# Running the row maxima of an attention unit eleven steps ahead of its scores in place of twelve

**Profiler page.** The page is one execution under the profiler, slowest core; times in us unless marked ns, Lnnn a source line. Parts: engine busy times, 40 slices in busy tenths (PEclk is TensorE's granted clock), DMA queues, the critical chain, the costliest instruction groups (busy, mean ns, idle before and its releaser), DMA issues.

```text
span 1177.2 us, 27562 instructions
## 1 busy us (share of the span) xinstructions
PE 1119.9 (95%) x9484; PEld 454.4 (39%) x9484; DVE 1011.4 (86%) x3100; ACT 886.4 (75%) x1700; POOL 761.5 (65%) x934
## 2 busy tenths in 40 slices
PE   3889999999999999999999999999999999999996
PEld 2323333434334343434334343433434343344433
DVE  7879989998999888998889989998889988988823
ACT  3348878787877878777777878778787777878774
POOL 3235746497747958389474977479582995748662
PEclk9979999999999999999999999999999999999999
DMA  6151052402541143411525025411534115240101
GB/s 180 57 149 33 10 133 93 110 17 86 141 128 39 33 127 111 115 31 34 151 91 121 16 89 139 128 39 33 142 96 116 31 35 150 74 102 20 55 2 54
DMA packets 69359, 97.49 MB, mean 83 GB/s; under 512 B 16478, under 2 KB 42468, under 8 KB 69220
## 3 DMA queue, kind: packets, MB, share of 16 engines
q1 hardware_dynamic: 69182, 95.72, 29.9%
q10 hardware_dynamic: 38, 0.01, 0.0%
HBM read 52.76 MB, written 34.47 MB: 74 GB/s over the span
## 4 chain that ended last, share of the span: by engine, by line
PE 60%; POOL 14%; DVE 8%; issue 6%; DMA 5%; ACT 4%; SPq 2%; POOLq 0%; DVEq 0%; ACTq 0%
PE ring L935 26%; PE acc L926 15%; PE st L875 10%; PE ring L902 7%; POOL xn L582 3%; DVE ring L1299 2%; POOL hf L1647 2%; ACT pexp L1132 2%; POOL pexp L1617 2%; DVE mx_s L1303 1%; DMA k_st<-parts_scratch 1%; POOL yn L1666 1%; DMA parts_scratch<-parts 1%; POOL so L1686 1%; POOL hT L1656 1%
## 5 line engine op out<-in xcount | busy, mean ns | idle before, releaser
L1132 ACT ACTIVATE pexp<-st 128x512 f32<-128x512 f32 x1152 | 622.7, 597 | 113.0 <-PE st L875 110.4
L1299 DVE CUSTOM_DVE_ANT_0 ring<-ring,tri 128x512 f32<-128x512 f32 (+3 forms) x1024 | 471.6, 521 | 22.3 <-PE ring L902 21.7
L1303 DVE TENSOR_REDUCE mx_s<-ring 128x1 f32<-128x512 f32 x512 | 327.6, 682 | 28.3 <-PE ring L902 26.5
L1617 POOL TENSOR_SCALAR_AFFINE_SELECT pexp<-pexp 128x512 f32<-128x512 f32 x256 | 158.0, 635 | 289.0 <-ACT pexp L1132 288.8
L926 PE MATMUL acc<-pexp,v_pad 128*17 128x512 f32 (+3 forms) x3072 | 304.5, 491 | 3.9 <-POOL pexp L1617 1.3
L902 PE MATMUL ring<-k_st,q_st 56*128 56x512 f16 (+5 forms) x1536 | 235.9, 326 | 9.5 <-ACT ups L1180 3.3
L875 PE MATMUL st<-q_st,k_st 58*128 58x512 f16 (+3 forms) x1536 | 235.5, 332 | 6.4 <-ACT pexp L1132 5.8
L875 PEld LDWEIGHTS st<-q_st,k_st 58*128 58x128 f16 x1536 | 62.2, 93 | 275.4 <-ACT pexp L1132 184.7
L1299 DVE DVE_READ_ACCUMULATOR2_ANT mx_s<- 128x1 f32 x1024 | 145.9, 142 | 0.0
L1647 POOL TENSOR_TENSOR hf<-ga,ups 128x512 f32<-128x512 f32 x96 | 122.0, 1272 | 7.0 <-issue 3.2
L926 PEld LDWEIGHTS acc<-pexp,v_pad 128*17 128x17 f32 x3072 | 61.8, 96 | 148.5 <-issue 128.1
(11 more groups left out here) (151 smaller groups left out, 1321.6 us busy)
## 6 DMA issues: line engine op xcount, KB each, us to landing
parts_scratch<-parts SPq DMA_DIRECT2D x32, 512.0 KB, 2.7
q_st<-parts_scratch SPq DMA_DIRECT2D x62, 192.0 KB, 4.7
k_st<-parts_scratch SPq DMA_DIRECT2D x62, 192.0 KB, 5.6
parts_scratch<-parts SPq DMA_DIRECT2D x32, 256.0 KB, 3.1
xo<-in_x SPq DMA_DIRECT2D x32, 256.0 KB, 3.0
out<-xo SPq DMA_DIRECT2D x32, 256.0 KB, 2.2
xn<-in_x SPq DMA_DIRECT2D x7, 1024.0 KB, 5.6
yn<-yT SPq DMA_DIRECT2D x224, 32.0 KB
```

Of the source, the lines that this page charges most:

```text
L1132: nc.scalar.activation(pexp[:, GH * (n % NSET) + j, :], st[:, (GH * n + j) % NST, :], ACT.Exp, scale=1.0 / (QK_SCALE * np.sqrt(D))).then_i ...
L1299: top_ = nc.vector.tensor_tensor_reduce(out=src, in0=src, in1=tri[:, CH - w:CH], scale=1.0, scalar=NEG, op0=ALU.add, op1=ALU.max, accum_ou ...
L1303: top_ = nc.vector.reduce_max(dst, src, AX.X)
L1617: nc.gpsimd.affine_select(out=t, in_=t, compare_op=ALU.is_ge, fill=0.0, base=0, pattern=[[0, GH], [1, P]], channel_multiplier=-1).then_inc ...
```

**Starting point.**

- median of 3 runs: 1179.24 us (1179.0 to 1180.19)
- profiled execution: 1179.21 us, span 1177.2 us
- TensorE (PE) busy: 1119.9 us, 95%
- VectorE (DVE) busy: 1011.4 us, 86%
- ScalarE (ACT) busy: 886.4 us, 75%
- GpSimd (POOL) busy: 761.5 us, 65%
- chain that ended last: PE 60%, POOL 14%, DVE 8%, issue 6%, DMA 5%, ACT 4%

**Reference program.**

```python
# x (8, 1024, 256); 16 heads of 16; hidden 768; weights of the MLP are int32, dequantised by 1/127
xn = layernorm(x)
# attention branch
q, k, v = split(xn @ W_attn + b_attn); q, k are turned by rope
att = softmax(where(causal, q @ k.T / 4, -inf))  # exact softmax: the row maximum is subtracted
s = (att @ v) @ W_proj + b_proj
# gated MLP branch
g = silu((silu(xn @ wg.T) * (xn @ wu.T)) @ wd.T)
out = x + s * g
```

**Modification.** The constant falls from 12 to 11. Every maxima item so stands one slot later against scores and tasks: the first of a unit go from slots 6, 15, 24 and 33 to 7, 16, 25 and 34, the last from slots 5, 14, 23 and 32 to 6, 15, 24 and 33. The prologue takes two items (one step) fewer, the last batch two more. The split of a unit, which stood behind the maxima of the first half of the slot before its MT, now stands behind those of the second half. The MT tasks keep their slots.

```diff
-LEAD = 12
+LEAD = 11
...
                     for half in range(2):
                         for m in maxima_at(kind, slot, half):
                             max_take(kind, i, m[1], m[2])
-                        if half == 0 and slot + 1 < SLOTS:
+                        if half == 1 and slot + 1 < SLOTS:
                             for t in tasks_at(kind, slot + 1):
                                 if t[0] == "MT":
                                     split_maxima(kind, i, t)
```

**Forecast.** TensorE was taken to set the body's pace, busy about 138 of 140 us. From 1179.2 us, minus 4 (operand load), minus 1 (ends), plus 0.3 (split) gave 1174.5 us, range 1168 to 1181 us.

**After the run.** The edit cost 0.63% of the run time.

The changed kernel takes 1185.85 us (median of 7 runs, 1183.38 to 1189.67) against 1179.24 us (7 runs, 1178.09 to 1180.64): 6.6 us or 0.63% slower, ratio 1.0063 with a 95% interval of 1.0045 to 1.0081. The times also spread more, over 6.3 us where before it was 2.6. The execution profiled after took 1188.24 us, so its trace shows somewhat more of the loss than the median has.

The account below looks back on a forecast made before the run.

Parts of the forecast that it names:

- VectorE's load is unchanged: In the body, some removed idle time passes on to ring waits on VectorE (14.8 us, 44 cases); so 4 of 6.4 us counted.
- TensorE's amount of work: In the body it does not change; only the 1.7 to 2.4 us per batch in which TensorE stands can be won.
- The operand load: At slot 24, first maxima of a batch no longer wait for the k_st DMA: up to 6.4 us back, 4 counted.
- The split: Moved behind the second half's maxima, before the transpose; it takes 0.218 us and costs little: 0.3 us lost over all.
- the strongest way to the other side: VectorE reaches the split late at 31 transposes, TensorE waits: 9 us more, 1188 us; slower by over 0.2% given 0.21.
- The two ends: Prologue loses one step of maxima, some 2.7 us of VectorE; last batch gains it, TensorE paying about 0.8: net 1 us less.

**Why the prediction was wrong.**

The forecast was 1174.5 us, faster; the kernel took 1185.85 us against 1179.24, slower. In what follows a slot is one of the 36 steps in which TensorE works through a batch, in two halves; a maxima item is a pair of matmuls in two banks of PSUM, of which VectorE takes the row maxima of a later unit; the ring is the four banks that these items and all other tasks use in turn. Lead 11 is the change, lead 12 the kernel before.

**The cause.** The slower time comes from the order in which kinds of maxima items meet the slots. Each item takes VectorE 1.29 us when it is one segment of 512 columns and 1.64 us when it is two of 384 and 128. The kernel before had a one-segment item in the first half of slots 7, 16 and 25, just ahead of a projection and the transposed maxima, where the ring of four banks is tight; one slot's shift put a two-segment item there. The bank comes free 0.35 us later, and the next half-slot of TensorE lengthens by as much: 8.4 us in sum over these slots of the eight batches. With the kernel of before and only the order of the items turned so that the same kinds meet the same slots as in the change, the kernel took 1184.99 us, 1.0051 times (1.0035 to 1.0068) the time of before: 5.7 us more, of the 6.6 us of the change, without any change of lead or split. With the change and the order turned back it took 1180.74 us, 5.1 us less than the changed kernel. With the change and only the one-segment and the two-segment item of a unit's first step swapped, it took 1181.29 us, 4.6 us less.

**The step that failed** is "VectorE's load is unchanged": the prediction took from the unchanged sum of VectorE's work (126 of 140 us) that the waits for the ring would not change. The work of each slot did. In a pipeline with four buffers what counts is the work within a few half-slots; the prediction named both kinds of maximum only as two rows of waits and gave neither a time. It also took from TensorE's 138 busy of 140 us that TensorE's amount of work, and so its busy time, would stay. The busy time itself stretches: two matmuls that overlap count once, and when the second waits for its bank, the pair takes 0.88 us in place of 0.53, some 0.77 of them counted as busy. The maxima's matmuls went from 235.9 to 245.8 us with the same mean of 326 ns. With the change and the order of items turned back they took 234.7 us, with the order alone changed 244.8 us.

**The operand load** was counted as 4 us won, out of a row of 6.4 us in 7 times, taken as the seven hand-overs to a next batch. That was a misreading: the row adds the waits of weight loads (3.8 us, 4 times) and of matmuls (2.5 us, 3 times) at the same four hand-overs. The wait did vanish, and slot 24 became 2.9 us shorter over the batches in each of the three traces with lead 11 and the rows of maxima still issued by SyncE, so the term was too large by 1.1 us even where nothing is lost behind it. Whether the gain lasts differs from one execution to the next. With the change and the halves of one step swapped it was kept in the trace: slots 26, 27 and 29 are 0.2 us longer. In the changed kernel's trace they are 3.8 us longer, and with the order of items turned back 8.5 us, for the most part in the seventh batch, where the whole chain of SyncE ran late: it issued the first load of k_st 13.9 and 14.2 us after the start of slot 20, against 12.3 us before and 10.4 us with the swapped halves. The rows of maxima stand behind it in the same queue, and TensorE, no longer stopped at slot 24, waited at slot 27 for 2.86 and 3.45 us. This is read from the traces, and it does not settle the typical time: with the order turned back the median is 1180.74 us, 1.0008 times (0.9998 to 1.0019) that of before, no gain that the measurement shows, but the profiled execution was 5.0 us above that median. Why the median shows no gain stays open. With the fourth unit's rows issued by ScalarE the kernel took 1199.63 us, as a 1 MB load now went ahead of them, so that run shows only that a delay of these rows holds up the start of the unit.

**The split** was counted as 0.3 us lost, and as the strongest way to the other side with 9 us. Moved alone it gave 1179.65 us, 1.0004 times (0.9995 to 1.0014): the small term was right, and the rival named for a slower time was not what made it slower. Before the next item VectorE had an idle moment of 0.24 us, into which the 0.22 us fits.

**The two ends** were counted as 1 us won. The first scores of the changed kernel start 2.8 us earlier (73.7 against 76.5 us), and 0.7 us of that is gone by the start of slot 5. But with only the split moved, which leaves the prologue as it was, they started 1.7 us earlier too, and 2.4 us were gone by then; in the other three kernels with lead 11, 0.3, 0.6 and 1.6 us were left. The last batch is 1.2 us longer. So the size of this term is not shown; no trace has more than 2.1 us of it.

**What to carry to other kernels.**

When work items of unequal cost are shifted against a table of tasks, compare them slot by slot: which item lands ahead of the slot whose buffers are tight, not whether the sums are equal. Here reordering the items alone moved the time by 5.7 us, nearly as much as the whole change (6.6 us). When a wait for a transfer is removed, look at the next transfer of the same chain and the time its reader arrives: here two traces of three show a later wait in place of the one removed. And before idle time is counted as gain, take it apart by engine: here 6.4 us in a list were 2.5 us of standing matmuls.

**What the runs showed of the hardware.**

A wait can sit inside the busy time of TensorE: two matmuls on different row halves overlap (0.38 us for the pair when both banks are free), and the pair takes 0.53 or 0.88 us when the second bank comes late. Of the 0.88 us about 0.77 count as busy; the gap of 0.11 us between the two is too short to be listed as a wait. The wait is to be seen at the second weight load, with 0.26 and 0.60 us.

Issuing two small transfers (8 KB each) from ScalarE in place of SyncE made the kernel 17 to 19 us slower, with a 1 MB load issued ahead of them in most batches. The Trainium skill, "DMA: Bandwidth & Descriptors", section "Issuing engines are not separate DMA queues", says that transfers of all issuing engines run on the same 16 DMA engines and interleave, and that another issuer saves only its issue time. The trace agrees in part: an issue took 0.53 us on ScalarE and 0.57 us on SyncE, and a load issued on SyncE delayed rows issued on ScalarE. But the order of the transfers changed with the issuer, and that cost more than anything saved. The second queue alone does not delay the rows: in both kernels, the batch without the load and the one where it was issued behind the rows had no added time in slots 26 and 27, and the five others were 1.2 to 5.6 us longer there. A run in which only the order is put back was not made.
